# VectorE's mask making in a gathered attention, pulled apart into one operation per step

### What is the reference?

```python
def _L1_gnn_ref(node_matrix, adjacency_matrix, Wks, Wqs, Wvs, Wo):
    adj = jnp.maximum(adjacency_matrix, eye)
    q = jnp.einsum('nd,hdk->hnk', node_matrix, Wqs)
    k = jnp.einsum('nd,hdk->hnk', node_matrix, Wks)
    v = jnp.einsum('nd,hdk->hnk', node_matrix, Wvs)
    scores = jnp.einsum('hqk,hmk->hqm', q, k) * kd ** (-0.5)
    scores = scores + IDENTITY_BIAS * eye - MASK_VAL * (1.0 - adj)
    att = jax.nn.softmax(scores, axis=-1)
    return jnp.einsum('hqm,hmk,hko->qo', att, v, Wo)

h = jnp.maximum(_layernorm(x, axis=-1), 0.0)
x = x + _L1_gnn_ref(h, adj, L1_gnn_Wks, L1_gnn_Wqs, L1_gnn_Wvs, L1_gnn_Wo)
```

### What was edited?

`expand` becomes four functions: `take_bits`, `make_mask`, `add_own` and `mark_own`. Each does one operation (`mark_own` for one slot), and `masks` places them ahead of the splits of different steps. The copies of the sums are now freed for ScalarE by the division's own increment of `att_ready`, which begins at 1, and VectorE no longer waits for its division at the end of a tile. SyncE's wait for the result is moved up by that 1.

```diff
--- before
+++ after
-        o_read = s.sem("o_read")
...
-                sp.wait_ge(att_ready, T + 1)
+                sp.wait_ge(att_ready, T + 2)
...
-                act.wait_ge(o_read, T + 1)
+                act.wait_ge(att_ready, T + 1)
...
-            dve.sem_inc(o_read, 1)
+            dve.sem_inc(att_ready, 1)
...
-            def expand(T, r):
+            def owns_of(r):
+
+                return [x for x in range(len(OWN)) if REGIONS[r][0] <= OWN[x] < REGIONS[r][1]]
+
+            def columns_of(r):
+
+                halves = REGIONS[r][2]
+                return halves[0] * HQ, HQ * len(halves)
+
+            def mark_own(T, x):
+
+                q0, n = columns_of([r for r in range(len(REGIONS)) if x in owns_of(r)][0])
+                nc.vector.tensor_scalar(own[:, x, q0:q0 + n], c.slot_one[:, q0:q0 + n], own_at[:, ds(T, 1), x:x + 1].rearrange("p o x -> p (o x)"),
+                                        sh.own_bias, ALU.is_equal, ALU.mult)
+
+            def take_bits(T, r):
 
                 a, b, halves = REGIONS[r]
-                n = b - a
-                w0, wn, q0 = halves[0] * HW, HW * len(halves), halves[0] * HQ
-                owns = [x for x in range(len(OWN)) if a <= OWN[x] < b]
+                q0, n = columns_of(r)
                 for j in range(a, b):
                     dve.wait_ge(slot_in[j], 16 * T + 16)
                 dve.sem_inc(waited, 1)
-                to = word[:, a:b, q0:q0 + wn * 16]
-                nc.vector.tensor_tensor(to.rearrange("p j (w b) -> p j w b", b=16),
-                                        kv[:, a:b, ds(sh.KV + T * BW + w0, wn)].bitcast(U16).unsqueeze(3).broadcast_to([P, n, wn, 16]),
-                                        c.bit_of[:].unsqueeze(1).unsqueeze(1).broadcast_to([P, n, wn, 16]), ALU.bitwise_and).then_inc(expanded, 1)
-                for x in owns:
-                    nc.vector.tensor_scalar(own[:, x, q0:q0 + wn * 16], c.slot_one[:, q0:q0 + wn * 16], own_at[:, ds(T, 1), x:x + 1].rearrange("p o x -> p (o x)"),
-                                            sh.own_bias, ALU.is_equal, ALU.mult)
+                of = kv[:, a:b, ds(sh.KV + T * BW + halves[0] * HW, n // 16)].bitcast(U16)
+                nc.vector.tensor_tensor(word[:, a:b, q0:q0 + n].rearrange("p j (w b) -> p j w b", b=16), of.unsqueeze(3).broadcast_to([P, b - a, n // 16, 16]),
+                                        c.bit_of[:].unsqueeze(1).unsqueeze(1).broadcast_to([P, b - a, n // 16, 16]), ALU.bitwise_and).then_inc(expanded, 1)
+
+            def make_mask(T, r):
+
+                a, b, _ = REGIONS[r]
+                q0, n = columns_of(r)
                 dve.wait_ge(expanded, 6 * T + 2 * r + 1)
                 dve.sem_inc(waited, 1)
-                nc.vector.tensor_scalar(mask[:, a:b, q0:q0 + wn * 16], to, 0.0, MASKED, ALU.is_equal, ALU.mult).then_inc(expanded, 1)
+                nc.vector.tensor_scalar(mask[:, a:b, q0:q0 + n], word[:, a:b, q0:q0 + n], 0.0, MASKED, ALU.is_equal, ALU.mult).then_inc(expanded, 1)
+
+            def add_own(T, r):
+
+                q0, n = columns_of(r)
+                first, last = owns_of(r)[0], owns_of(r)[-1]
                 dve.wait_ge(expanded, 6 * T + 2 * r + 2)
                 dve.sem_inc(waited, 1)
-                m = mask[:, OWN[owns[0]]:OWN[owns[-1]] + 1, q0:q0 + wn * 16]
-                nc.vector.tensor_tensor(m, m, own[:, owns[0]:owns[-1] + 1, q0:q0 + wn * 16], ALU.add).then_inc(masked, 1)
+                m = mask[:, OWN[first]:OWN[last] + 1, q0:q0 + n]
+                nc.vector.tensor_tensor(m, m, own[:, first:last + 1, q0:q0 + n], ALU.add).then_inc(masked, 1)
...
-                dve.wait_ge(att_ready, T + 1)
-                dve.sem_inc(o_read, 1)
-
-            EXPAND = {1: (0, 1), 7: (0, 2), NU - 5: (1, 0)}
+
+            def masks(T, u, last):
+
+                if u in (0, 6):
+                    take_bits(T, 1 if u == 0 else 2)
+                if u in (1, 7):
+                    make_mask(T, 1 if u == 1 else 2)
+                if u in (2, 8):
+                    add_own(T, 1 if u == 2 else 2)
+                if u == 4:
+                    mark_own(T, u)
+                if not last:
+                    if u == 9:
+                        mark_own(T + 1, 0)
+                    if u == 11:
+                        take_bits(T + 1, 0)
+                    if u == 12:
+                        make_mask(T + 1, 0)
+                    if u == 13:
+                        add_own(T + 1, 0)
+                    if u in (14, 15, 16):
+                        mark_own(T + 1, u - 13)
 
             def step(T, last):
                 for u in range(NU):
-                    if u in EXPAND:
-                        by, r = EXPAND[u]
-                        if not (last and by == 1):
-                            expand(T + by, r)
+                    masks(T, u, last)
                     if exists(last, u + AHEAD):
                         split(*later(T, u))
                 finish(T)
 
-            expand(0, 0)
+            for x in range(4):
+                mark_own(0, x)
+            take_bits(0, 0)
+            make_mask(0, 0)
+            add_own(0, 0)
             for u in range(AHEAD):
                 split(0, u)
```

### Where does the old version spend its time?

The page is one execution under the profiler, slowest core; times in us unless marked ns, Lnnn a source line. Parts: engine busy times, 40 slices in busy tenths (PEclk is TensorE's granted clock), DMA queues, the critical chain, the costliest instruction groups (busy, mean ns, idle before and its releaser), DMA issues. The chain is left out here.

```text
span 2229.4 us, 83512 instructions
## 1 busy us (share of the span) xinstructions
PE 2002.1 (90%) x33551; PEld 1614.2 (72%) x33551; DVE 1324.9 (59%) x2535; ACT 1090.3 (49%) x1532; POOL 735.2 (33%) x753
## 2 busy tenths in 40 slices
PE   3897999999999598998789999999999999999688
PEld 2456888888888244454478888888888888888644
DVE  4553333333332467787567777777777777777534
ACT  2662222222221332232267777777777777777411
POOL 1000000000000009999844444444444444444100
PEclk9998999999999698999899999999999999999899
DMA  5006434434430733322498889989889998889284
GB/s 174 0 0 235 161 141 164 165 141 160 169 141 25 191 117 95 92 80 86 144 300 297 290 294 299 308 294 299 288 296 302 299 299 294 291 297 301 90 302 151
DMA packets 170311, 450.08 MB, mean 202 GB/s; under 512 B 58803, under 2 KB 62900, under 8 KB 166134
## 3 DMA queue, kind: packets, MB, share of 16 engines
q0 software_dynamic: 64912, 266.50, 36.1%
q1 hardware_dynamic: 100998, 119.64, 16.7%
q10 hardware_dynamic: 4320, 62.92, 7.4%
HBM read 396.49 MB, written 52.50 MB: 201 GB/s over the span
## 5 line engine op out<-in xcount | busy, mean ns | idle before, releaser
L1737 POOL DMA_INDIRECT gt_kv<-key_value_rows,all_key_at x448 | 462.1, 1032 | 515.6 <-PE gt_psO L1807 492.4
L602 PE MATMUL ga_psO<-l_emx,ga_colsT 128*128 128x260 f16 x4096 | 473.9, 273 | 0.0
L1835 ACT ACTIVATE gt_kT<-gt_psK 128x1024 f16<-128x1024 f16 x448 | 456.0, 1018 | 13.9 <-PE gt_psK L1773 13.8
L1842 ACT ACTIVATE gt_e<-gt_psS 128x512 f32<-128x512 f32 x544 | 325.4, 598 | 241.0 <-PE gt_psS L1793 181.9
L1805 PE MATMUL gt_psO<-gt_kv,gt_phi 128*128 128x65 f16 x3584 | 376.9, 193 | 57.6 <-DVE gt_plo L1906 57.2
L602 PEld LDWEIGHTS ga_psO<-l_emx,ga_colsT 128*128 128x128 bf16 x4096 | 386.7, 97 | 54.6
L1906 DVE TENSOR_TENSOR gt_plo<-gt_e,gt_phi 128x512 f16<-128x512 f32 x544 | 376.9, 693 | 79.9
L1805 PEld LDWEIGHTS gt_psO<-gt_kv,gt_phi 128*128 128x128 f16 x3584 | 334.4, 96 | 67.2 <-issue 65.5
L1806 PE MATMUL gt_psO<-gt_kv,gt_phi 128*128 128x64 f16 x3584 | 377.2, 195 | 2.3 <-issue 2.3
L1793 PEld LDWEIGHTS gt_psS<-gt_q,gt_kT 128*128 128x128 f16 x8704 | 328.9, 98 | 67.3 <-issue 3.2
L1807 PE MATMUL gt_psO<-gt_kv,gt_plo 128*128 128x65 f16 x3584 | 375.7, 192 | 0.4 <-issue 0.4
(11 more groups left out here) (194 smaller groups left out, 2019.4 us busy)
## 6 DMA issues: line engine op xcount, KB each, us to landing
ga_rows<-in_adj ACTq DMA_DIRECT2D x30, 2048.0 KB, 7.6
key_value_rows<-pj_row SPq DMA_DIRECT2D x32, 514.0 KB, 3.1
gt_q<-query_tiles SPq DMA_DIRECT2D x128, 128.0 KB
l0v_xm<-in_x SPq DMA_DIRECT2D x8, 1024.0 KB
ga_xt<-in_x SPq DMA_DIRECT2D x32, 256.0 KB
x<-ga_x SPq DMA_DIRECT2D x32, 256.0 KB
pj_h<-x SPq DMA_DIRECT2D x8, 1024.0 KB, 6.5
query_tiles<-pj_query SPq DMA_DIRECT2D x64, 128.0 KB, 2.5
```

Of the source, the lines that this page charges most:

```text
L602: mm = nc.tensor.matmul(psO[:, k, b, 0:sh.GC], colsT[:, k, j * P:(j + 1) * P], emx[:, j, q, b * sh.GC:(b + 1) * sh.GC], start=j == 0 and q ...
L1737: nc.gpsimd.indirect_dma_start(out=kv[:, j, :], out_offset=None, in_=rowD, in_offset=bass.IndirectOffsetOnAxis(ap=key_at[:, T, j:j + 1], a ...
L1835: nc.scalar.activation(kT[:, j % KEYS, :], psK[:, j % 2, :], ACT.Copy).then_inc(keys_ready, 1)
L1842: nc.scalar.activation(e[:, par], psS[:, par], ACT.Exp, scale=scale / W_SCALE).then_inc(exp_done, 1)
```

### How fast was the old version?

| | |
|---|---|
| time, median of 3 runs (lowest to highest) | 2226.91 us (2226.0 to 2227.2) |
| the profiled execution: its own time, its span | 2231.01 us, 2229.4 us |
| TensorE busy over the span | 2002.1 us (90%) |
| VectorE busy | 1324.9 us (59%) |
| ScalarE busy | 1090.3 us (49%) |
| GpSimd busy | 735.2 us (33%) |
| from 1420 to 1620 us: TensorE, VectorE, ScalarE busy | 188.93, 151.19, 152.99 us |
| the same stretch: granted TensorE clock, share of the DMA engines | 1.00, 0.90 |

### What did the forecast say?

TensorE was taken to set the gathered stage's pace, waiting for VectorE's low halves. Waits of 1.85 us a tile fall to 0.5, gaining 1.35 us over 31 tiles, some 42 us: 2227 less 42 is 2185 us, between 2168 and 2212.

### Did it help?

New time over old: 0.9743, so faster.

The changed kernel takes 2170.16 us (median of 4 runs, 2168.19 to 2171.35) against 2227.05 us (4 runs) before. The ratio is 0.9743, with a 95% interval from 0.9726 to 0.9759: 57 us less.

A forecast was written before the change was run, and what follows sets the result against it.

The forecast's parts named there:

- two waits a tile: Gathered stage: TensorE's product of weights and values waits for VectorE's low halves, 0.59 and 1.26 us, 55.4 us in 60 waits.
- the second block's first piece: Mask work of 0.50 us moved one step earlier, ahead of a split that waited 0.66 us for ScalarE anyway, so free.
- the 0.87 us of the second block that stay behind: Rest of the second block of mask work, in steps 7 to 9; about 0.4 us still ends as a TensorE wait.
- the 0.1 us that it left of the first wait: TensorE's 0.59 us wait after the first block was expected to go but for about 0.1 us.
- the first block's 0.59 us: TensorE's wait after the first 1.66 us mask block; pieces of at most about 0.55 us remove all but about 0.1.
- dropping the wait on the division: VectorE no longer waits for its division at the tile's end; claimed to take almost nothing off the path.
- The feared slow side: First region's bits one step sooner, gathers late by 1.9 us, half reaching TensorE: about 15 us net, 2242 us; slower 0.05.
- the forecast gain of 42 us: TensorE's waits in the gathered stage fall from 1.85 to 0.5 us, 1.35 us a tile over 31 tiles.

### Why was the prediction right in direction and range, and where it was wrong?

The main cause: TensorE paced the gathered stage and stood idle twice in each tile until VectorE's low halves (the second of the two 16-bit halves of the weights) came, 55.4 us in 60 waits before and 0.2 us after, with the same TensorE work. Each of the two waits has an edit that removes it. Pulling apart the last region's mask block took the second wait (1.26 us a tile): that block alone apart gave 2192.69 us against 2229.57, a gain of 37 us. Dropping VectorE's wait for its own division took the first (0.59 us a tile): alone it gave 2207.19 us, a gain of 22 us. The two together, with the other blocks left whole, took 2170.94 us, as much as the whole change. Pulling apart the other two blocks also acts on the first wait, but less: with all blocks apart and VectorE's wait for its division kept, the kernel took 2180.29 us, 12 us less than with the last block alone apart.

- That TensorE sets the pace, and that nearly all of its idle time comes from two waits a tile: right. From 1120 to 2060 us of the kernel before, they are 55.4 of 59.7 us in which its products were not busy. In the stretch from 1420 to 1620 us the products are busy for 199.56 of 200 us after the change, for 188.93 before. The Trainium skill, in "Perfetto Trace Analysis", section "Optimizing Scalar/DVE Operations", says that breaking up instructions may let work finish sooner where VectorE is not saturated but makes other engines wait; here no instruction was broken up but a block of whole instructions was spread, and the runs agree in that form, 37 us for one block.
- That the second block's first piece is free, one step earlier, behind a wait for ScalarE: right. It still ends 0.26 us before ScalarE's result comes.
- That of the 0.87 us of the second block that stay behind, about 0.4 us a tile remain as a TensorE wait: this step failed, and it is the mis-sized term of the sum. The 0.87 us were read from the block, less its first piece's profiled 0.50 us. Apart, the mask, the sum and the new mark take 0.18, 0.10 and 0.14 us, 0.42 together, since each runs into its neighbour, and the sum no longer stands idle for 0.15 us until the block's own mask is written. TensorE's products do not wait there any more: one wait of 0.2 us is left in the whole stretch from 1120 to 2010 us. The 0.4 us on 31 tiles are 12 us of the 15 by which the forecast was too high; the 0.1 us that it left of the first wait are the other 3. How much of the 0.4 us went by the cheaper pieces alone was not measured.
- That the first block's 0.59 us go because it is cut into pieces: the size was right, the cause only in part. With the block whole and only the division's signal changed, that wait was gone too. With all blocks apart and VectorE's wait for its division kept, a part of it stayed: 2180.29 us, and idle weight loads of 0.29 us in a tile. The forecast credited the weaker of the two edits that act on this wait.
- That dropping the wait on the division takes almost nothing off the path: this step failed. VectorE stood 0.80 us behind each division, in 30 tiles of 30, and began the next tile's splits that much later; after the change the gap is 0.13 us. Putting back the wait alone, with no increment behind it, brought back a stop of 0.84 us and 2179.34 us. The stop is the wait and, behind it, the turn of VectorE's loop. With the wait, in the tile read, the loop's branch starts 0.2 us after the division's end, a register operation follows about 0.2 us behind the branch, and the next tile's first operation begins 0.80 us after the division's end. Without the wait the branch starts 0.6 us before the division's end, and the loop turns while VectorE divides. The Trainium skill, in "Advanced Engine Details and Errata", section "Sequencer Loop", has the sequencer push an engine instruction into a queue and then read the next one. The trace agrees: the branch starts within 0.1 us of the start of a division of 0.69 us. The Trainium skill, in the same page's section "Control Flow Timing", has about 108 ns for a compare-and-branch. The trace has 56 ns for this one, which decides, and which is a small part of the 0.80 us.
- The feared slow side, gathers that come too late for the earlier mask: it did not occur. From 1120 to 2000 us VectorE's bit operation waits for no gather, though a gather now lands in a median of 6.2 us against 5.9 before, and the DMA engines' share rose from 0.90 to 0.94. The sum of that rival does not come out either: half of 1.9 us on 31 tiles is 29 us, which makes 2256 us where the waits stay, and 2214 us where the forecast gain of 42 us holds, but not 2242.
- That the earlier place of the pieces would do without the cutting: it does not. With the division's signal and all three blocks whole, one step earlier, the kernel took 2218.89 us, slower than with its blocks in their old steps (2207.19 us). But the place has a share in the second wait: it was 0.63 us with the last region's block whole and one step earlier, against 1.26 us. By that row, moving only this block would leave about 20 us of its 39 us, an estimate (0.63 us on 31 tiles) that no run tested.

### What carries over to other kernels?

Where a helper engine has time to spare and the pacing engine still waits for it at the same places in each round, look at what stands ahead of the awaited operation, and cut or move only that block: here, once the wait at the loop's end was gone, only one of three blocks mattered, the one where the steps had the least room: with it alone apart the kernel took 2170.94 us, with all three apart 2170.16. At the end of a loop's body, do not let an engine wait for its own last result only to pass on a signal that the operation itself can give; the wait also holds back the turn of the loop, which here could run while the operation did. And price small operations by the distance from their start to the start of the next one in a stream, not by their share of a chain that waits for itself.

### What was not expected of the hardware?

- A wait of VectorE for its own division at the end of a loop's body left 0.80 us between two operations, since the loop's branch and register operations came after it. A wait for its own result inside the body, the division's for the reciprocal ahead of it, left 0.18 us. Without the wait the branch started 0.6 us before the division ended, and 0.13 us or nothing was left.
- Small operations of VectorE between two larger ones without a wait of their own cost less than their profiled duration: 0.10 us from start to next start for a sum of 0.18 us, 0.14 us for a mark of 0.23 us.
- The idle time of TensorE's weight loads followed the measured time better than that of its products: with all mask blocks apart and VectorE's wait for its division kept, the products waited for the low halves 0.3 us in the whole stretch, while the loads were idle for 13.2 us, 8 us more than in the whole change, and the time was 10 us longer by the medians, 7 by the ratios.
